# Attention layers: normalised tokens made by ScalarE instead of VectorE

**Profiler page.** The page is one execution under the profiler, slowest core; times in us unless marked ns, Lnnn a source line. Parts: engine busy times, 40 slices in busy tenths (PEclk is TensorE's granted clock), DMA queues, the critical chain, the costliest instruction groups (busy, mean ns, idle before and its releaser), DMA issues. The chain is left out here.

```text
span 2256.5 us, 41638 instructions
## 1 busy us (share of the span) xinstructions
PE 1785.9 (79%) x12330; PEld 1476.5 (65%) x12330; DVE 1662.7 (74%) x3870; ACT 1137.7 (50%) x2912; POOL 974.2 (43%) x1161
## 2 busy tenths in 40 slices
PE   3999476766988879788587888278888688888999
PEld 1777465654666679688355555178887566657998
DVE  1555799985999868544588888467777599977776
ACT  1333477773666644355355555233333366665555
POOL 0000132322665547300477775467776366642221
PEclk8999689996999989999699999689999899998999
DMA  5000980002000012344200000000000100000000
GB/s 177 1 0 0 335 313 0 0 0 70 1 0 0 0 57 76 104 150 141 74 28 28 27 27 15 19 1 0 0 0 1 38 1 0 0 0 11 19 23 24
DMA packets 90076, 99.42 MB, mean 44 GB/s; under 512 B 6177, under 2 KB 85109, under 8 KB 89973
## 3 DMA queue, kind: packets, MB, share of 16 engines
q1 hardware_dynamic: 83829, 81.38, 10.9%
q0 software_dynamic: 6144, 16.79, 2.3%
HBM read 39.95 MB, written 58.20 MB: 43 GB/s over the span
## 5 line engine op out<-in xcount | busy, mean ns | idle before, releaser
L1379 POOL TENSOR_TENSOR L_prob<-L_raw,L_inv 128x512 f32<-128x512 f32 x192 | 206.2, 1074 | 233.2 <-DVE L_inv L1177 232.6
L1293 ACT ACTIVATE L_pt<-ps 128x512 f32<-128x512 f32 x192 | 114.7, 597 | 150.4 <-PE ps L1014 146.1
L1160 DVE TENSOR_REDUCE L_neg_max<-ps 128x8 f32<-128x616 f32 x192 | 152.4, 794 | 46.7 <-PE ps L998 46.2
L84 PE MATMUL ps<-L3f_xt_hi,L3f_w_hi 128*128 128x256 f32 x512 | 149.4, 292 | 5.5 <-DVE L3f_w_lo L1436 5.5
L2208 ACT ACTIVATE L3f_act<-ps,expert_b 128x256 f32<-128x256 f32 x256 | 107.3, 470 | 91.3 <-PE ps L84 91.3
L1270 ACT ACTIVATE L_raw<-ps,L_neg_max 128x77 f32<-128x77 f32 x384 | 118.6, 337 | 55.6 <-DVE L_neg_max L1160 55.3
L84 PE MATMUL ps<-L3f_xt_lo,L3f_w_hi 128*128 128x256 f32 x512 | 145.5, 284 | 0.0
L84 PE MATMUL ps<-L3f_xt_hi,L3f_w_lo 128*128 128x256 f32 x512 | 145.4, 284 | 0.0
L1390 POOL DMA_INDIRECT w_ffn<-slots,slot_at x64 | 64.3, 1004 | 163.1 <-POOLq L135 152.3
L1014 PE MATMUL ps<-ident,L_prob 128*128 128x128 f32 x768 | 129.0, 292 | 2.5 <-ACT L_pt L1296 2.5
L768 POOL TENSOR_TENSOR L0f_hq<-L0f_h_magic,L0f_magic 128x1024 bf16<-128x1024 f32 x32 | 60.6, 1893 | 143.6 <-ACT L0f_h_magic L715 143.6
(11 more groups left out here) (395 smaller groups left out, 6411.5 us busy)
## 6 DMA issues: line engine op xcount, KB each, us to landing
slots<-zero_rows SPq DMA_DIRECT2D x6, 5760.0 KB, 35.8
w_ffn<-slots SPq DMA_DIRECT2D x39, 256.0 KB, 2.7
slots<-w_ffn SPq DMA_DIRECT2D x39, 256.0 KB, 2.2
x_resid<-in_x SPq DMA_DIRECT2D x1, 4096.0 KB, 17.1
out_x<-x_resid SPq DMA_DIRECT2D x16, 256.0 KB, 2.1
w_ffn<-in_w_t SPq DMA_DIRECT2D x2, 1024.0 KB, 8.9
w_ffn<-in_expert_w SPq DMA_DIRECT2D x2, 1024.0 KB, 6.4
ctx_t<-in_ctx_t SPq DMA_DIRECT2D x1, 1232.0 KB, 5.5
```

Of the source, the lines that this page charges most:

```text
L84: last = pe.matmul(out, lhs[a], rhs[b], start=start and i == 0, stop=stop and i == 2)
L1160: v.tensor_reduce(nm, sc, X_AXIS, ALU.max, negate=True).then_inc(maxed, 1)
L1293: a.activation(pt[:, m, :, t * P:(t + 1) * P], c.ps[:, PT_BANK + n % 2, :].rearrange("p (i s) -> p i s", i=NP), ACT.Copy).then_inc(pt_done, 1)
L1379: g_.tensor_tensor(prob[:, n, 0:HC * C64].rearrange("p (h s) -> p h s", s=C64), src[:, :, 0:C64], by.broadcast_to([P, HC, C64]), ALU.mult)
```

**Timings so far.**

| what | value |
| --- | --- |
| median of three runs | 2259.92 us (2257.19 to 2262.16) |
| the profiled execution's own time | 2258.25 us |
| its span in the profile | 2256.5 us |
| busy over the span: PE, DVE, ACT, POOL | 79%, 74%, 50%, 43% |
| 580 to 860 us (in the first attention layer and behind it): busy PE, DVE, ACT, POOL | 241.65, 239.82, 171.91, 162.70 us of 280 |
| granted clock of TensorE in that stretch | 0.96 |

**Task.**

```python
def _layernorm(x, axis=-1, eps=1e-05):
    m = jnp.mean(x, axis=axis, keepdims=True)
    v = jnp.var(x, axis=axis, keepdims=True)
    return (x - m) / jnp.sqrt(v + eps)

def _L1_xattn_ref(x_q, x_k, x_v, W_Q, b_Q, W_K, b_K, W_V, b_V, W_O, b_O):
...
    Q = (x_q @ W_Q + b_Q).reshape(B, L, H, dk).transpose(0, 2, 1, 3)
    K = (x_k @ W_K + b_K).reshape(B, S, H, dk).transpose(0, 2, 1, 3)
    V = (x_v @ W_V + b_V).reshape(B, S, H, dk).transpose(0, 2, 1, 3)
    scores = jnp.einsum('bhld,bhsd->bhls', Q, K) / jnp.sqrt(jnp.float32(dk))
    attn = jax.nn.softmax(scores, axis=-1)
    ctx = jnp.einsum('bhls,bhsd->bhld', attn, V)
    ctx = ctx.transpose(0, 2, 1, 3).reshape(B, L, H * dk)
    out = ctx @ W_O + b_O
    return out

    x = x + _L1_xattn_ref(_layernorm(x, axis=-1), ctx_1024, ctx_1024, ...)
```

**Modification.** In the attention layers the two instructions per batch that make the normalised tokens, (x - mean) * rstd, leave VectorE's list. ScalarE makes them as x * rstd + shift, after the exponentials of unit 1 and before the copies of the values. GpSimd prepares shift = -(mean * rstd) with two small multiplications behind the power that gives rstd. The list places differ too: on VectorE the pair stood behind the sums of unit 0.

```diff
@@ -890,7 +890,7 @@
 
         wq, wk, wv, wo = (core.w_att[:, i * KC * D:(i + 1) * KC * D].rearrange("p (k n) -> p k n", k=KC) for i in range(4))
         bias_col, bo_row = c.att_bias_col[name], sb("bo_row", [1, D])
-        norm = Norm(core, name, ctx)
+        norm = Norm(core, name, ctx, on_act=True)
         wq_s = [sb("wq_hi", [P, KC, D], F32R), sb("wq_lo", [P, KC, D], F32R)]
         wo_s = [sb("wo_hi", [P, KC, D], F32R), sb("wo_lo", [P, KC, D], F32R)]
         bo_rows = sb("bo_rows", [P, D], F32R)
@@ -1216,8 +1216,6 @@
                     v.tensor_tensor(rows, rows, c.ps[:, O_BANK, :].rearrange("p (t d) -> p t d", t=TB), ALU.add).then_inc(x_done, 1)
                 if exists(f):
                     sums(f, q, 0)
-                if exists(g):
-                    norm.dve_xn(v, g, p, lambda v: v.wait_ge(norm.turned, upto(b, 1)))
                 if exists(f):
                     max_shift(f, q, 2)
                     keep_tail(f, q)
@@ -1315,6 +1313,9 @@
                     keep(b, "tail0")
                 if exists(f):
                     exps(f, q, 1)
+                if exists(g):
+                    norm.act_xn(a, g, p, lambda a: a.wait_ge(norm.turned, upto(b, 1)))
+                if exists(f):
                     place_values(f, q)
                 if exists(b):
                     keep(b, "unit2")
```

**Outcome.** The edit cost 1.6% of the run time.

The changed kernel takes 2296.09 us (median of 4 runs, 2290.83 to 2300.24) against 2260.38 us before (4 runs), so it is 35.7 us slower. The measured ratio is 1.0164, 95% interval 1.014 to 1.0188; the quotient of the two medians is 1.0158. The profiled execution, the slowest of the four, took 2300.24 us with a span of 2298.5 us.

What follows compares the result with a forecast made beforehand. It took VectorE as nearly full, but the attention steps as held by late tokens through ScalarE and TensorE. 32 x 0.45 + 16 x 0.6 = 24 us, about 20 after absorption: 2259.9 + 20 = 2280 us, range 2258 to 2297.

Steps and rivals of the forecast that it cites:

- VectorE's relief is not worth its 70 us: Attention layers: 70 us could go by VectorE's count alone, but its freed 1.47 us a step is spent waiting.
- The tokens come 0.55 us later in the first layer and 0.75 us in the second: Attention layers: tokens ready at about 658.4 instead of 657.85 in the first, 0.75 us later in the second.
- The step gets 0.45 us longer in the first and third layer: First and third attention layers: late xt_hi and fourth unit's scores make VectorE wait, about 0.45 us a step, 32 steps.
- The other reason it named: TensorE's in-order list: later transposes delay the attention matmuls and the fourth unit's scores, for which L1160 at 660.38 waits.
- The second layer's 0.6 us a step: Second attention layer: of the tokens' 0.75 us lateness, 0.6 us counts as the step's, in 16 steps.
- Some steps absorb a part: Attention layers: some steps absorb part of the summed 24 us, so about 20 us are left.
- GpSimd's shift costs nothing: Attention layers: GpSimd's two small multiplications end before its next large work and cost nothing.
- The strongest way to the other side, VectorE as the limit: Attention layers: VectorE is the limit, a third of 70 us comes through, 2237 us; chance of over 0.2% faster 0.18.

**Why the prediction was right in direction and too small in size.**

The prediction said slower, 2280 us, by 20 us; measured are 35.7 us. The direction and the place were right, the size was too small by a factor of 1.8, and 2296 us sits at the very end of the range, 2258 to 2297; by the measured ratio (1.0164 x 2260.38 = 2297.5) it is just beyond it. The step that failed most is the price of a late token in the second attention layer: it was put at 0.6 us a step, with TensorE's clock left out, and measured 1.09 us.

**The main cause.** Each of the three attention layers runs 16 steps, one batch each. In every step ScalarE makes the normalised tokens later than VectorE did, and TensorE, which takes its list in order, stands at their transposes and holds up the attention matmuls and the scores behind them, which need nothing of these tokens. In the first layer the transposes started 5.17 us behind the step's statistics before, and 5.86 us after. Putting the attention matmuls ahead of the transposes, with everything else as changed, brought the time from 2296.09 to 2263.26 us, against 2260.38 us before. Making the tokens earlier on ScalarE, with the same work there, brought it to 2264.41 us. In the second attention layer the longer wait had a second price: in 12 of 13 steps instead of 8 TensorE then ran matmuls at half rate, and about 10 us of the 36 are that. The Trainium skill, "PSUM — Partial Sum Buffer", section "Engine vs sequencer instructions", says that matmuls start and complete in program order; the trace agrees, as the attention matmuls L1049 start 0.49 us behind the transposes in both kernels, however late those are. The Trainium skill, "TensorE: Matmul & The Clock Gate", section "What's actually happening", says that the clock is set by how busy the engine has lately been; the runs with 16 useless matmuls in the wait agree, with a granted clock of 1.00 in all 13 steps of that layer behind its first two.

Point by point:

- **VectorE's relief is not worth its 70 us: right.** The prediction said that the freed 1.47 us a step would be spent waiting. With the pair given back to VectorE on top of the change, the kernel took 2293.94 us against 2296.09 us: the relief was worth nothing.
- **The tokens come 0.55 us later in the first layer and 0.75 us in the second: right.** Counted from the step's statistics, the transposes start 0.69 and 0.68 us later. ScalarE's pair took 1.12 us, forecast 1.1. The prediction counted 16 narrow exponentials ahead of it; there are eight, each followed by a read of its accumulator, and the time of their end was read rightly all the same.
- **The step gets 0.45 us longer in the first and third layer, by ScalarE's late copy of the transposed tokens' high part (xt_hi), for which VectorE waits before it can subtract (xt_lo): the size was too small and the first reason wrong.** Measured are 0.64 and 0.58 us in the even flow. With ScalarE's work added to the kernel before, and the tokens still made by VectorE on time, a step was only 0.14 us longer. The other reason it named, the scores held up behind the transposes, carries most of the rest: each of the two kernels that undo the lateness, the attention matmuls ahead of the transposes and the pair amid the exponentials, has steps of 15.22 us, where the changed kernel has 15.66 us and the kernel before 15.02 us. The prediction also read a wait for these scores where there was none yet: before the change they were ready at 660.18, and VectorE's maximum (L1160) started at 660.38, straight behind xt_lo.
- **The second layer's 0.6 us a step: the step that failed most.** It is (304.39 - 288.05) / 15 = 1.09 us. The prediction took 0.75 us of lateness and counted 0.6 us of it. With TensorE's clock held up by extra matmuls in both kernels, the loss was 0.41 us a step, so a discount was right in kind; what was left out is the clock. The kernel before already showed steps of 18.4 and 19.55 us in this layer, with granted clocks of 1.00 and 0.91, and a wait of 2.2 us ahead of these very transposes in the step read for it. A forecast that makes such a wait longer has to price the slow steps too. There were 12 of 13 instead of 8, and each cost more, 20.36 - 18.76 = 1.60 us where it had been 1.16: 12 x 1.60 - 8 x 1.16 = 9.9 us, the clock's part again. Of the 16 us by which the forecast fell short, about 8 lie in this term (16 x 0.49), about 5 in the first and third layer (32 x 0.14, from the 15 steps measured, 0.59 us each) and 4 in what was said to be absorbed.
- **Some steps absorb a part: wrong in the even flow.** In the first layer every step of it was longer by 0.6 to 0.7 us. Only the layer's very first step, while it fills up, was shorter, by 0.6 us.
- **GpSimd's shift costs nothing: in line with the runs.** With both the shift and ScalarE's pair added to the kernel before, the time was 2262.13 us, at most 0.2% more for the two together. In the profile of the changed kernel the shift is ready at 660.31 and GpSimd's next product starts at 661.53, behind 1.23 us of waiting.
- **The strongest way to the other side, VectorE as the limit: did not happen.** VectorE was busy for 115.3 of 124 us in the first layer before. With its pair gone and the tokens made early enough by ScalarE, it was busy for 105.1 of 124 us, and yet the steps took 15.22 us and not less than the 15.02 us of before. So VectorE's load alone did not set the step; what did set the 15.02 us was not isolated.

What stays open: the 0.2 us a step that both of these kernels leave in the first and third layer. ScalarE's added load by itself gives 0.14 us; the rest was not isolated.

**What to carry to other kernels.**

When work moves to another engine, ask first when its result is ready and what stands behind its consumer in that engine's list; look also whether the old engine has waits left afterwards, as here, where the load taken off it was worth nothing. If the result must be later, move independent work ahead of the consumer; here that was one swap in TensorE's list, worth 33 us. And a wait of TensorE is priced with its clock: look for steps of two lengths in the kernel before, because they show what a step with half-rate matmuls costs.

**What the runs showed of the hardware.**

- TensorE can be faster with more to do. Sixteen matmuls without use, 2.28 us in a wait of 2.9 us, took the second layer's 15 steps from 304.39 to 285.89 us, and in the kernel before from 288.05 to 279.71 us (the whole: 2247.04 us against 2258.84, ratio 0.9947).
- Half-rate stretches became more frequent with the wait ahead of the transposes, in the 13 steps of the second layer behind its first two: 6 of 13 with the attention matmuls ahead of the transposes (waits of 1.6 to 1.7 us, once 2.5), 7 of 13 with the pair amid the exponentials (1.7 to 2.4 us), 8 of 13 before (waits of 2.2 to 2.8 us), 12 of 13 after (2.9 to 3.4 us), none with the extra matmuls (waits of 1.3 us and less). The wait alone does not decide it: before, waits of 2.2 us stood in steps of both kinds.
- VectorE's pair was slow where a GpSimd product ran beside it. The second instruction of a pair took about 1.14 us, the first 0.41 us. The kernel before in 640 to 740 us (duration ns min/median/max), half of the instructions at each end:

```profile
L845 DVE TENSOR_SCALAR L_ln_xn<-x_resid,L_ln_mean_var,L_ln_rstd x14: 412/777/1145, 641.1 to 731.6; 128x256 f32 x14
```

The GpSimd product that ran beside the pair of one step of the first layer (the pair ran from 656.38 to 657.85 us), and the second layer's first pair, which had no product beside it (start, us, engine, line):

```profile
656.57 1.13 POOL L1379 TENSOR_TENSOR L_prob<-L_raw,L_inv 128x512 f32<-128x512 f32 x1 [1.66 <-DVE L_inv L1177]
...
1094.98 0.73 DVE L845 TENSOR_SCALAR L_ln_xn<-x_resid,L_ln_mean_var,L_ln_rstd 128x256 f32<-128x256 f32 x2 [0.85 <-POOL L_ln_rstd L823]
```

The product ran until 657.70 us, so the pair's second instruction ended just behind it. Of the 96 such instructions in the three attention layers, the 49 that began while a GpSimd product ran took 1.14 to 1.31 us, and the 47 others 0.36 to 0.42 us. The Trainium skill, "SBUF — State Buffer", section "Who interferes with whom", says that the two engines share one pair of ports, and that when VectorE runs in a mode that takes this pair too, the engine that issues first holds it for its whole instruction and blocks the other; the trace is in line with it, and no run here moved the product away. So the engine that was relieved had, by an estimate from these durations, spent half of the 1.47 us blocked, and its tokens could have been ready some 0.7 us earlier.
